# Combining softmax kept slot by slot, expert mixes moved to the end, and the ends of three stages reordered

## What was changed

The combining softmax stays in the slot layout. VectorE takes the maximum over the 8 experts for each slot row and token, TensorE transposes it (four transposes with those that spread the result), VectorE takes each token's maximum and subtracts it from the logits, and ScalarE exponentiates after the last expert's GELU. VectorE and GpSimd split the result. The sums come from an added column of ones in the experts' outputs (258 columns instead of 256), and the division follows the mixes. All mixes run after the last second layer, token tile by token tile. The first layers run two experts ahead, with three hidden and three w2 places. The row norm of routing is one power of the variance, with gamma no longer scaled by 16. Maxima of the column logits are taken for each token tile and joined. The first dispatch is not split. The last three slot transposes and scalings move to cross-attention's end, and the order at self-attention's end changes, where ScalarE now scales the first tile of xn2.

```diff
-            def scales(t):
-
-                pool.wait_ge(eps_done, 2 * T + t + 1)
-                nc.gpsimd.tensor_tensor(powers[:, t], moments[:, t], exponents[:], ALU.pow).then_inc(root_ready, 1)
...
-            scales(0)
-            scales(1)
+            inverse_std(2, 0)
             split_xn3(0)
+            inverse_std(2, 1)
             split_xn3(1)
...
+            def split_combine(j):
+                pool.wait_ge(comb_hi, j + 1)
+                to = comb_t[:, 2 * j:2 * j + 2].rearrange("p e n -> p (e n)")
+                nc.gpsimd.tensor_tensor(to.lo, log[:, j], to.hi_value(), ALU.subtract).then_inc(comb_ready_pool, 1)
+
+            split_combine(0)
+            split_combine(2)
...
+            def scale_rows():
+
+                act.wait_ge(xn2_centred, 1)
+                act.wait_ge(rstd_done, T + 1)
+                nc.scalar.activation(xn2[:, 0, :], xn2[:, 0, :], ACT.Copy, scale=rstd[:, 1, 0:1]).then_inc(xn_ready, 1)
...
-            def row_exponentials(t):
-                act.wait_ge(row_max_ready, t + 1)
-                nc.scalar.activation(row_exp[:, t, :], pair_of_banks(2 * t), ACT.Exp, bias=row_max[:, t:t + 1],
-                                     accum_out=comb_sum[:, t:t + 1]).then_inc(row_exp_ready, 1)
+            def combine_exponentials(j):
+                act.wait_ge(shifted, j + 1)
+                nc.scalar.activation(log[:, j], log[:, j], ACT.Exp).then_inc(comb_exp_ready, 1)
...
             col_exponentials(0)
             col_exponentials(1)
@@ -749,25 +766,27 @@
             col_exponentials(2)
             split_dispatch(1)
             col_exponentials(3)
-            copy_logits(0)
+            split_dispatch(2)
             copy_inputs(0)
-            split_dispatch(2)
-            copy_logits(1)
-            split_dispatch(3)
             copy_logits(2)
             copy_logits(3)
+            split_dispatch(3)
+            copy_logits(0)
+            copy_logits(1)
             copy_inputs(1)
-            row_exponentials(0)
             copy_inputs(2)
-            row_exponentials(1)
             copy_inputs(3)
 
 
+            def round_weights(e):
+                act.wait_ge(w_in[e], 2 * DMA)
+                if DEPTH <= e < 2 * DEPTH:
+                    act.wait_ge(o_psum, e - DEPTH + 1)
+                elif e >= 2 * DEPTH:
+                    act.wait_ge(h_psum, 2 * (e - DEPTH) + 2)
+                nc.scalar.copy(w2_place(e).hi[:], w2_of(e)).then_inc(w2_hi, 1)
+
             for e in range(E):
-                if e == 1:
-
-                    act.wait_ge(comb_psum, T)
-                    nc.scalar.copy(comb_t.hi[:, T - 1].rearrange("p e n -> p (e n)"), pair_of_banks(2)).then_inc(comb_hi, 1)
                 for n in range(2):
                     act.wait_ge(h_psum, 2 * e + n + 1)
                     hidden = hidden_bank(e, n)
@@ -776,14 +795,15 @@
                         m = nc.scalar.activation(hidden[:, k, :], hidden[:, k, :], ACT.Gelu, bias=b1[:, e, n * HK // 2 + k:n * HK // 2 + k + 1])
                     m.then_inc(h_ready, 1)
                     act.wait_ge(h_ready, 2 * e + n + 1)
-                    if e >= RING:
-                        act.wait_ge(o_psum, e - RING + 1)
-                    nc.scalar.copy(hid_split.hi[:, e % RING, n * HK // 2:(n + 1) * HK // 2], hidden).then_inc(h_hi, 1)
-                if RING <= e + 1 < E:
-
-                    act.wait_ge(w_in[e + 1], 2 * DMA)
-                    act.wait_ge(o_psum, e)
-                    nc.scalar.copy(w2_split[(e + 1) % RING].hi[:], w2_of(e + 1)).then_inc(w2_hi, 1)
+                    if e >= DEPTH:
+                        act.wait_ge(o_psum, e - DEPTH + 1)
+                    nc.scalar.copy(hid_split.hi[:, e % DEPTH, n * HK // 2:(n + 1) * HK // 2], hidden).then_inc(h_hi, 1)
+                if e == 0:
+                    round_weights(RING)
+                elif RING <= e < E - 1:
+                    round_weights(e + 1)
+            for j in range(EP):
+                combine_exponentials(j)
...
-                variance = mean_var[:, layer, t, 1:2]
-                if layer == 2:
-
-                    nc.vector.tensor_scalar(moments[:, t, 1:2], variance, float(D), None, ALU.mult)
-                nc.vector.tensor_scalar(moments[:, t, 0:1] if layer == 2 else var_eps[:, layer, t:t + 1], variance, EPS, None, ALU.add).then_inc(eps_done, 1)
...
-                dve.wait_ge(root_ready, t + 1)
-                nc.vector.tensor_scalar(clamped[:, t:t + 1], powers[:, t, 1:2], powers[:, t, 0:1], 1e-12, ALU.mult, ALU.max).then_inc(clamped_ready, 1)
-                dve.wait_ge(clamped_ready, t + 1)
-                nc.vector.reciprocal(inv[:, t:t + 1], clamped[:, t:t + 1]).then_inc(inv_ready, 1)
+                dve.wait_ge(rstd_done, 2 * T + t + 1)
                 dve.wait_ge(xl_ready, t + 1)
-                dve.wait_ge(inv_ready, t + 1)
-                nc.vector.tensor_scalar(xn3[:, t, :], xl[:, t, :], powers[:, t, 0:1], inv[:, t:t + 1], ALU.mult, ALU.mult).then_inc(xn3_ready, 1)
+                nc.vector.tensor_scalar(xn3[:, t, :], xl[:, t, :], rstd[:, 2, t:t + 1], None, ALU.mult).then_inc(xn3_ready, 1)
...
-            copy_prob(10)
             maximum(15)
+            copy_prob(11)
             inverse(14)
             residual(0, 0)
             statistics(1, 0)
-            copy_prob(12)
             inverse(15)
-            layer_norm(xn2, 1, 0).then_inc(xn_ready, 1)
+            nc.vector.tensor_scalar(xn2[:, 0, :], X[:, 0, :], mean_var[:, 1, 0, 0:1], None, ALU.subtract).then_inc(xn2_centred, 1)
+            copy_prob(13)
             copy_prob(14)
             copy_xt2(0)
             copy_ctx(0, 1)
             maximum(16)
-            maximum(17)
             residual(0, 1)
             statistics(1, 1)
+            maximum(17)
+            layer_norm(xn2, 1, 1).then_inc(xn_ready, 1)
+            inverse(16)
             maximum(18)
-            inverse(16)
-            layer_norm(xn2, 1, 1).then_inc(xn_ready, 1)
+            copy_xt2(1)
             maximum(19)
-            copy_xt2(1)
             inverse(17)
...
+            def half_of(j, t):
+                return bank[j].rearrange("p (s n) -> p s n", s=2)[:, :, t * P:(t + 1) * P]
+
+            def first_maximum(j):
+                dve.wait_ge(half_psum, j + 1)
+                nc.vector.tensor_reduce(half_max[:, j, :], half_of(j, 0), AX.X, ALU.max, negate=True).then_inc(half_max_ready, 1)
+
+            def scale_first(pairs):
+
+                dve.wait_ge(half_max_ready, EP - 1 if pairs.start == 0 else EP + 1)
+                nc.vector.tensor_tensor(half_max[:, pairs], half_max[:, pairs], slot_inv[:].rearrange("p (j s) -> p j s", s=2)[:, pairs], ALU.mult).then_inc(half_max_ready, 1)
+
             def col_maximum(j):
                 dve.wait_ge(col_psum, j + 1)
-                nc.vector.tensor_reduce(raw_max[:, j, :], bank[j].rearrange("p (s n) -> p s n", s=2), AX.X, ALU.max, negate=True).then_inc(raw_max_ready, 1)
+                nc.vector.tensor_reduce(raw_max[:, j, :], half_of(j, 1), AX.X, ALU.max, negate=True).then_inc(raw_max_ready, 1)
                 dve.wait_ge(raw_max_ready, j + 1)
-                nc.vector.tensor_tensor(col_max[:, j, :], raw_max[:, j, :], slot_inv[:, 2 * j:2 * j + 2], ALU.mult).then_inc(col_max_ready, 1)
+                dve.wait_ge(half_max_ready, EP if j < EP - 1 else EP + 2)
+                for s in range(2):
+                    m = nc.vector.scalar_tensor_tensor(col_max[:, j, s:s + 1], raw_max[:, j, s:s + 1], slot_inv[:, 2 * j + s:2 * j + s + 1], half_max[:, j, s:s + 1],
+                                                       ALU.mult, ALU.min)
+                m.then_inc(col_max_ready, 1)
 
...
-            def row_maximum(t):
-                dve.wait_ge(row_psum, t + 1)
-                nc.vector.tensor_reduce(row_max[:, t:t + 1], pair_of_banks(2 * t), AX.X, ALU.max, negate=True).then_inc(row_max_ready, 1)
-
-            def split_combine(t):
-                dve.wait_ge(comb_psum, t + 1)
-                to = comb_t[:, t].rearrange("p e n -> p (e n)")
-                if t == 0:
-                    nc.vector.tensor_copy(to.hi, pair_of_banks(0)).then_inc(comb_hi_dve, 1)
-                    dve.wait_ge(comb_hi_dve, 1)
-                else:
-                    dve.wait_ge(comb_hi, 1)
-                nc.vector.tensor_tensor(to.lo, pair_of_banks(2 * t), to.hi_value(), ALU.subtract).then_inc(comb_ready, 1)
+            def slot_maxima():
+
+                dve.wait_ge(log_ready, EP)
+                for t in range(T):
+                    mine = log[:].rearrange("p j (s n) -> p n (j s)", s=2)[:, t * P:(t + 1) * P]
+                    nc.vector.tensor_reduce(slot_max[:, t], mine, AX.X, ALU.max).then_inc(slot_max_ready, 1)
+
+            def token_maxima():
+
+                dve.wait_ge(max_psum, 1)
+                nc.vector.tensor_reduce(token_max[:], bank[1][:, :S].rearrange("p (t n) -> p t n", t=T), AX.X, ALU.max).then_inc(token_max_ready, 1)
+
```

(249 more changed lines are left out.)

66 lines of the change are left out of this document (31 added, 35 removed).

## What the kernel has to compute

```python
xn = rmsnorm(x, norm_gamma)                  # x is already layer-normed
sn = rmsnorm(slot_embeds, slot_norm_gamma)
logits = jnp.einsum('bnd,esd->bnes', xn, sn)
dispatch = jax.nn.softmax(logits, axis=1)    # over tokens
combine = jax.nn.softmax(logits.reshape(b, n, e * s), axis=-1)   # over all 1024 slots
slots = jnp.einsum('bnd,bnes->besd', xn, dispatch)
h = jax.nn.gelu(jnp.einsum('besd,edh->besh', slots, w1) + b1[None, :, None, :], approximate=False)
eo = jnp.einsum('besh,ehd->besd', h, w2) + b2[None, :, None, :]
out = jnp.einsum('bmd,bnm->bnd', eo.reshape(b, e * s, DIM), combine)
```

## Where the time went without the edit

| | |
|---|---|
| Median of 3 runs | 164.65 us |
| The profiled execution's own time | 164.22 us |
| Its span on the slowest core | 162.2 us |
| TensorE matmul busy | 154.2 us (95%) |
| VectorE busy | 94.8 us (58%) |
| ScalarE busy | 109.9 us (68%) |
| GpSimd busy | 84.2 us (52%) |
| TensorE's share of the chain that ended last | 74% |

### Profiler output for the unedited kernel

The page is one execution under the profiler, slowest core; times in us unless marked ns, Lnnn a source line. Parts: engine busy times, 40 slices in busy tenths (PEclk is TensorE's granted clock), DMA queues, the critical chain, the costliest instruction groups (busy, mean ns, idle before and its releaser), DMA issues.

```text
span 162.2 us, 4057 instructions; the slowest of 8 cores (161.5 to 162.2 us)
## 1 busy us (share of the span) xinstructions
PE 154.2 (95%) x1577; PEld 134.4 (83%) x1577; DVE 94.8 (58%) x216; ACT 109.9 (68%) x341; POOL 84.2 (52%) x76
## 2 busy tenths in 40 slices
PE   7799999999999999988899989999999999999993
PEld 7679777777778867565699879999999999999992
DVE  4386966258447748898628868596234262424352
ACT  3088777999546749696216995998866868686600
POOL 5269445983825605574340009740957557393800
PEclk9999999999999999999999999999999999999999
DMA  3799999920000009999982000000899984000001
GB/s 77 230 287 301 317 330 300 283 79 1 4 0 0 6 4 304 257 283 308 302 300 67 0 0 4 0 0 0 237 278 323 290 265 169 0 4 0 0 0 65
DMA packets 13986, 23.02 MB, mean 142 GB/s; under 512 B 784, under 2 KB 11024, under 8 KB 13840
## 3 DMA queue, kind: packets, MB, share of 16 engines
q1 hardware_dynamic: 13968, 22.77, 45.9%
HBM read 22.51 MB, written 0.26 MB: 140 GB/s over the span
## 4 chain that ended last, share of the span: by engine, by line
PE 74%; DVE 10%; ACT 4%; DMA 3%; issue 2%; DVEq 2%; POOL 1%; SPq 1%; POOLq 0%
PE banks L1550 18%; PE banks L114 9%; PE banks L115 8%; PE banks L116 8%; PE banks L1224 6%; PE banks L1285 4%; DMA queries<-in_queries 3%; PE banks L1478 3%; DVE neg_max L865 3%; PE banks L1149 2%; PE banks L1182 2%; PE banks L1314 2%; ACT log L727 2%; ACT col_prob L721 1%; PE banks L1262 1%
## 5 line engine op out<-in xcount | busy, mean ns | idle before, releaser
L392 POOL TENSOR_TENSOR prob<-prob,rsum 128x512 f32<-128x512 f32 (+2 forms) x24 | 23.8, 1000 | 18.0 <-DVE rsum L872 13.9
L574 ACT ACTIVATE prob<-banks,neg_max 128x256 f32<-128x256 f32 (+1 forms) x64 | 26.2, 430 | 6.6 <-DVE neg_max L865 5.9
L504 POOL TENSOR_TENSOR w_split_lo<-early_w,w_split_hi 128x2048 fp32r<-128x2048 f32 x4 | 18.3, 4570 | 18.7 <-DVE w_split_hi L1065 13.6
L504 POOL TENSOR_TENSOR w_split_lo<-late_w,w_split_hi 128x2048 fp32r<-128x2048 f32 x4 | 18.3, 4580 | 13.6 <-ACT w_split_hi L786 13.6
L1071 DVE TENSOR_TENSOR hid_lo<-banks,hid_hi 128x512 fp32r<-128x512 f32 x16 | 11.0, 691 | 24.5 <-ACT hid_hi L781 24.5
L776 ACT ACTIVATE banks<-banks,lasting 128x128 f32<-128x128 f32 x64 | 18.0, 346 | 3.0 <-PE banks L1550 2.7
L865 DVE TENSOR_REDUCE neg_max<-banks 128x2 f32<-128x512 f32 (+1 forms) x24 | 15.6, 673 | 6.6 <-PE banks L1224 5.9
L114 PE MATMUL banks<-w_split_hi,hid_hi 128*128 128x256 f32 x64 | 18.7, 292 | 0.0
L116 PE MATMUL banks<-w_split_lo,hid_hi 128*128 128x256 f32 x64 | 18.1, 283 | 0.0
L115 PE MATMUL banks<-w_split_hi,hid_lo 128*128 128x256 f32 x64 | 18.1, 283 | 0.0
L1550 PE MATMUL banks<-inp,early_w 128*128 128x128 f32 x128 | 14.9, 275 | 0.0
(11 more groups left out here) (166 smaller groups left out, 388.2 us busy)
## 6 DMA issues: line engine op xcount, KB each, us to landing
early_w<-in_w SPq DMA_DIRECT2D x8, 1024.0 KB, 13.3
late_w<-in_w SPq DMA_DIRECT2D x8, 1024.0 KB, 15.9
slot_emb<-in_slot_embeds SPq DMA_DIRECT2D x1, 1024.0 KB, 14.1
b<-in_b SPq DMA_DIRECT2D x1, 1024.0 KB, 8.0
cross_kv<-in_cross_kv SPq DMA_DIRECT2D x1, 641.0 KB, 8.7
cross_q<-in_cross_q SPq DMA_DIRECT2D x1, 641.0 KB, 10.7
values<-in_values SPq DMA_DIRECT2D x1, 384.0 KB, 6.8
out<-in_out SPq DMA_DIRECT2D x1, 384.0 KB, 9.5
```

The source lines that it names most:

```text
L392: nc.gpsimd.tensor_tensor(rows, rows, along(rsum[:, g % ROWS, own], "p (s a) -> p s a", (P, own.stop - own.start, size), a=1), ALU.mult).t ...
L504: nc.gpsimd.tensor_tensor(part.lo[:], w2_of(e), part[:].hi_value(), ALU.subtract).then_inc(w2_lo, 1)
L574: m = nc.scalar.activation(prob[:, r, s * size:(s + 1) * size], score_bank(g)[:, s * size:(s + 1) * size], ACT.Exp, bias=neg_max[:, r, s:s ...
```

## A guess before measuring

The prediction took TensorE to bound the expert loop, where the change removes most. Its terms: 164.65 - 3.2 - 1.8 - 0.5 - 0.7 + 0.3 = 158.7 us, range 156.6 to 161.4 us.

## Measured

The kernel now needs 3.3% less time.

The kernel after takes 159.2 us (158.8 to 159.37), where the kernel before took 164.55 us beside it: 0.9667 of its time, 95% interval 0.9642 to 0.9693, so 5.35 us less. Spans went from 162.2 to 157.6 us on the slowest core. All eight cores show the same picture, but the weights of the first query product land at different times (7.28 us on core 3 before, 7.71 us on core 2 after), so stages are compared from that product, or over their own length.

The account below looks back on a forecast made before the run.

Parts of the forecast that it names:

- Transposes: Expert loop: sixteen logit transposes (1.97 us) and sixteen weight transposes (1.75 us) go, four come (0.5 us); net 3.2 us less.
- Earlier first layer and half maxima: From 84.9 to 100 us: first expert's matmuls before the last slot fill, half maxima before second token tile; 1.8 us less.
- Routing norm: On the chain from 78.03 to 78.55 us: the clamp and the reciprocal go, 0.5 us less.
- self-attention's end: VectorE's normalising of xn2 (0.42 us) moves to ScalarE, orders change, nine filler products go; 0.7 us less.
- crowding: At cross-attention's end: the matmuls for slots moved there cost 0.1 us more.
- The end: Each result tile now waits for a reciprocal, 0.2 us more with its semaphore.
- Starving: Expert loop: late combining weights or loaded weights leave TensorE standing some 6 us, 165.3 us; slower by over 0.3%: chance 0.04.

## Review

### Why the prediction was right in its sum, and where its steps missed

The forecast was 158.7 us, with 156.6 to 161.4 us as the range; it took 159.2 us. **The main cause of the gain is TensorE work taken away from a stretch in which TensorE is the limit**: 32 transposes of the combining softmax made way for four. The unbroken TensorE run to the last mix went from 62.76 to 59.10 us, and 3.28 us of that are transposes (1.97 + 1.75 - 0.44; 3.0 us without a start-up that the 1.97 us contain). With 6.25 us of idle products put back into this stretch of the new kernel, it grew by 6.25 us and the kernel took 165.0 us. That the sum came within 0.5 us is in part luck: two terms of it were too large, by 0.7 and 0.8 us, and 0.3 us at the last output that it did not hold and an end that cost nearly nothing made up for some of that.

- **Transposes, 3.2 us forecast: 3.28 us.** Right in size. The reason given, that TensorE was busy for 39.00 us out of 39.00 from 109 to 148 us, does not reach them: they ran from 96.60 and from 103.58 us, ahead of that window. TensorE had no gap there either, but the transposes of the logits also covered a wait. That they could go at no cost is due to the first expert's first layer, which runs there now: with it put back behind the last slot fill, TensorE waited 1.9 us for a bank, the granted clock fell behind that gap on six of eight cores, and the kernel took 162.4 us. Likewise VectorE's long maxima are hidden only by the second first layer ahead: with one, TensorE waited 2.6 us for them, more at the end, and the kernel took 165.8 us, more than before the change.
- **Earlier first layer and half maxima, 1.8 us forecast: 1.08 us.** The halves were mis-sized. A whole maximum took 0.69 us and its scaling 0.16; the second half takes 0.42 us, and joining it with the first costs two operations of 0.35 us together. The exponential starts 0.85 us after the maximum instead of 0.92: 0.07 us won. The rest is the third slot fill, which ends 0.7 us earlier, and a wait for logits of 0.3 us that is gone. The fill's part was not in the forecast's reasons: ScalarE now rounds the third part of the dispatch weights ahead of the copies of logits and of the experts' inputs, 7.35 us after the first maximum and not 8.30 us. Whether leaving out the first split had a share in it was not tried apart.
- **Routing norm 0.5 us and self-attention's end 0.7 us: 0.36 us together.** The step that failed was to add a saving on the chain without asking who serves its consumer next. The first tile was normalised 1.67 us earlier (69.60 us from the first query product, not 71.27), but the column logits started 0.20 us earlier, because ScalarE first scaled the slots (1.57 us) that the same change had moved there. With those slots back in self-attention the last result came 0.47 us earlier; with only ScalarE's order swapped there, 0.43 us. The "crowding" had been priced at 0.1 us. At self-attention's end the second residual came 0.30 us earlier; the nine fillers taken out had only filled a wait. Cross-attention's second tile did not get even that: its sum came at 71.67 us from the first query product, where it had come at 71.59 us, with the moved slot transposes ahead of it on TensorE.
- **The end, 0.2 us more: 0.05 us more.** The reciprocal's 0.18 us is there, but the two tiles no longer queue for VectorE and the store (0.4 us, by the kernel that mixes both together). Not forecast: mixing one tile over seven experts first also hides the split of the last output, 0.3 us, which is part of the run above.
- **Starving, the forecast's way to 165.3 us, did not come about.** (Its own 6 us on top of 158.7 us make 164.7 us.) TensorE stayed busy and the last combining weights were ready in time. It was a real risk all the same: with one first layer ahead TensorE lost 6.0 us, 2.8 us to the tokens' maxima and 2.3 us to late outputs and combining weights at the end, and the kernel took 165.8 us.

The Trainium skill, "TensorE: Matmul & The Clock Gate", section "HAM oscillation — how this bites in real kernels", tells of a kernel in which waits put TensorE back to its low clock and every following stretch starts slow. The trace with the first layer held back agrees in kind, for a single stretch: TensorE was busy for 0.57 us of 2 us on core 4, then its granted clock was 0.61 and 0.77; two of the eight cores kept the full clock behind the same gap. In the kernels before and after it stayed at 1.00 through this stretch.

### What to carry to other kernels

Where one engine works without a break, count its instructions: what is taken away comes out one for one, provided that other ready work stands where the removed work had been covering a wait. Pay for a longer chain on another engine with independent work queued ahead of it, here a second first layer, and make sure of cover at both ends of the loop. When a chain is shortened, look at the next engine's queue: 1.67 us won ahead of ScalarE became 0.20 us, because other work had been put in front.

### What the runs showed of the hardware

- An fp32 product of 128x128 by 128x128 took two TensorE instructions, 0.22 us; an fp32 transpose took one, 0.11 us from start to start. A filler product of fp32 zeros cost twice a transpose here; one of zeros rounded to fp32r showed as one instruction, 0.11 us.
- VectorE's maximum over 1024 logits a partition took 1.21 to 1.23 us from PSUM in order, and 1.95 to 2.01 us from SBUF as 128 maxima over 8 values lying 256 elements apart. The Trainium skill, "VectorE: DVE Perf Modes", section "The perf-mode tier table (the rule you actually need)", puts every `tensor_reduce` in its slowest mode, from SBUF and PSUM alike; here two of the same count differ by some 0.75 us. Stride and memory were not tried apart.
- GpSimd's first split of 128x2048 took 5.49 us, while VectorE worked on SBUF operands; the later ones took 4.55 to 4.60 us. This was not isolated.
- One gap of 1.9 us cost 1.6 us more in clock on the cores where it fell, nearly its own length again.
